# Two transformer layers with attention and routed experts: projections by four batches, routing inside the attention loop, one block

## The chip, the cores and the metric

The kernel runs on one core of one Trainium2 chip. The metric is the device time of one execution in microseconds. The core's engines run side by side and meet at semaphores: TensorE (PE) for matrix products, VectorE (DVE), ScalarE (ACT), GpSimd (POOL), and SyncE (SP), which here only issues DMAs.

## The reference

There are 32 batches of 128 tokens of 128 numbers, `x`, and as many context tokens, `ctx`. Two layers follow each other, each of cross attention and of a routed feed-forward part, both with a residual:

```python
x = x + L0_xattn(_layernorm(x), ctx, ctx, ...)
x = x + L0_ffn(_layernorm(x), ...)
x = x + L1_xattn(_layernorm(x), ctx, ctx, ...)
x = x + L1_ffn(_layernorm(x), ...)

# attention: q = x Wq^T + bq, k, v alike; 16 heads of 8 numbers
probs = softmax(q k^T * scale); out = (probs v) Wo^T + bo
# experts: softmax over 8 gate logits, the two largest kept and divided by their sum
h = silu((x Wg^T + bg) * (x Wu^T + bu))      # layer 0, width 408
h = silu(x W1^T) * (x W3^T)                  # layer 1, width 256
y = sum over the two chosen experts of weight * (h Wdown^T + b)
```

The context is the same in both layers. The precision asked for is that of float32.

## The kernel before

The kernel is a sequence of blocks, each with one stream of instructions per engine, and a barrier between blocks: constants, then for each layer `attention`, `route`, `experts` and `combine`. X, all tokens, stays in SBUF.

*attention* (L147) goes over 32 batches in a software pipeline: `pipeline` (L216) writes out the first and the last steps and keeps a hardware loop of four steps between. In step n PE transposes the tokens and the context of batch n+2 and projects them (`project`, L315: four fp32 matmuls of 128 columns each for q and for k, into four groups of four heads, each head in a slot of 32 rows), computes the scores of batch n in fp32r (`scores`, L328) and the transposed scores of batch n-2 (L337), weighs the values of n-2 (L347), and transposes and projects the outputs of n-3. An fp32 product is made from fp32r parts: high and low parts of q and k stand in separate rows of a slot. ACT adds the bias (L453), POOL multiplies by a row mask (L301, L305) and DVE subtracts (L517, L551). For the second operand the rows must be spread block-diagonally over four heads; SP does this with four DMAs each for keys (`KB`) and queries (`QB`) of every batch (`spread`, L254). DVE takes the row maximum of the scores (L498), writes it in two parts into NM, and PE's transposition of NM (L371) is added to the queries, so that the exponentials (L444, ACT) are taken of shifted scores. At the head of the block SP issues the prefetch of all expert weights ahead of the first `spread`.

*route* (L572) normalises all 32 batches, computes the gate logits, and then runs one chain of operations on DVE over all batches at once: softmax, the two largest, the count of earlier tokens of the same expert (`earlier`, PE at L687), slots, and a table of which token stands in which slot, made by 64 matmuls of one-hot matrices (AT_LO, AT_HI, WHO; L695). The slots are sorted by expert and padded to tiles of 128 rows: 72 tiles. Normalised rows go to DRAM (`xn_rows`). Here the weights are split as well: w_high by ACT (L708), w_low by POOL (L653).

*experts* (L845) goes over 72 tiles. POOL gathers 128 rows by an indirect DMA (L910) and scatters 128 result rows (L915). PE transposes the rows, multiplies high and low parts by the tile's expert (three fp32r matmuls each for two matrices, L950), transposes the hidden numbers (L972) and multiplies them by `dw` (L965). The expert's number is read by PE from `expert_of` for each tile (`expert`, L936), in layer 0 by DVE too.

*combine* (L1051) loads the two result rows of each token in four quarters (L1072), scales and adds them.

## Time and profile before

| | |
|---|---|
| median of 2 runs | 1261.38 us (1261.26 and 1261.5) |
| profiled execution, span | 1260.7 us, 26108 instructions |
| PE, weight loads | 916.6 us (73%), 720.8 us (57%) |
| DVE | 786.5 us (62%) |
| ACT | 603.8 us (48%) |
| POOL | 560.8 us (44%) |
| mean granted clock of PE | 0.860 |

Busy shares are means over stages with very different limits; the page's 40 slices show them:

```profile
PE   2029999999860299999941899999994426777780
DVE  4018888888559766666636788888885592222224
ACT  2006767777512055555533567777762213444443
POOL 7003333333133766666726333333323166777770
PEclk9559999999955599999975899999996557999995
```

Each digit is the busy share of a slice of 31.5 us in tenths. The two layers are seen one after the other: attention (PE at 9), routing (PE at 0 to 4), experts.

### The profile page before, as it was taken

How to read it: one execution, taken by the hardware profiler on the slowest of the kernel's cores; microseconds unless marked ns; L12 is line 12 of the kernel's file. 1: busy time of each engine (PE TensorE's matmuls, PEld its weight loads, DVE VectorE, ACT ScalarE, POOL GpSimd, SP SyncE). 2: the span in 40 equal slices, each digit the busy share in tenths (PEclk: the TensorE clock that was granted, in tenths of full speed). 3: DMA queues.
4: the chain of work that ended last, by engine and by line, in shares of the span. 5: the costliest groups of instructions: out<-in, count | busy, mean ns of one | idle time of the engine just before them, and what ended most of it. 6: DMA issues, size and time to landing. Idle time of an engine off the chain costs nothing. (4 is left out here: it accounts for less than half of the span.)

```text
span 1260.7 us, 26108 instructions
## 1 busy us (share of the span) xinstructions
PE 916.6 (73%) x7176; PEld 720.8 (57%) x7177; DVE 786.5 (62%) x1728; ACT 603.8 (48%) x1628; POOL 560.8 (44%) x563
## 2 busy tenths in 40 slices
PE   2029999999860299999941899999994426777780
PEld 2016777777460298888941677777763425666660
DVE  4018888888559766666636788888885592222224
ACT  2006767777512055555533567777762213444443
POOL 7003333333133766666726333333323166777770
PEclk9559999999955599999975899999996557999995
DMA  6103333333240011111136333333332001111117
GB/s 214 36 30 76 77 75 75 77 75 73 47 173 0 6 43 47 47 48 46 46 99 188 68 77 77 75 77 75 77 62 63 12 1 40 53 50 52 50 50 206
DMA packets 129524, 87.12 MB, mean 69 GB/s; under 512 B 15969, under 2 KB 123489, under 8 KB 128609
## 3 DMA queue, kind: packets, MB, share of 16 engines
q1 hardware_dynamic: 120264, 67.68, 22.1%
q0 software_dynamic: 9216, 18.89, 5.0%
q8 instruction: 22, 0.36, 0.1%
q14 instruction: 22, 0.18, 0.1%
HBM read 37.23 MB, written 15.73 MB: 42 GB/s over the span
## 5 line engine op out<-in xcount | busy, mean ns | idle before, releaser
L498 DVE TENSOR_REDUCE MX_L<-bank 128x4 f32<-128x512 f32 x256 | 170.1, 685 | 67.6 <-PE bank L328 64.4
L301 POOL TENSOR_TENSOR HK_L<-ZK_L,k_low_L 128x512 fp32r<-128x512 f32 x64 | 66.5, 1040 | 289.0 <-ACT ZK_L L453 289.0
L915 POOL DMA_INDIRECT results<-Y_F,index x144 | 142.0, 986 | 73.6 <-ACT Y_F L998 47.9
L444 ACT ACTIVATE E_L<-bank 128x512 f32<-128x512 f32 x256 | 147.2, 600 | 47.8 <-PE bank L337 42.7
L910 POOL DMA_INDIRECT XG_F<-xn_rows,index x144 | 141.9, 985 | 44.1 <-issue 30.5
L328 PE MATMUL bank<-KB_L,QS_L 128*128 128x512 f32 x256 | 105.1, 451 | 61.1 <-DMA KB_L<-KS_L 58.7
L965 PE MATMUL bank<-dw_L,HT_F 102*128 (+2 forms) x864 | 128.4, 285 | 18.8 <-issue 15.2
L965 PEld LDWEIGHTS bank<-dw_L,HT_F 102*128 102x128 f32 (+2 forms) x864 | 108.4, 192 | 37.5 <-issue 34.7
L1022 DVE TENSOR_TENSOR XL_F<-bank,XH_F 128x128 fp32r<-128x128 f32 x144 | 41.2, 286 | 138.3 <-ACT XH_F L987 138.3
L950 PE MATMUL bank<-w_high_L,XH_F 128*128 x288 | 106.9, 371 | 21.7 <-issue 16.7
L337 PE MATMUL bank<-QB_L,KS_L 128*128 128x512 f32 x256 | 112.7, 441 | 4.6 <-DMA QB_L<-QA_L 4.5
L305 POOL TENSOR_TENSOR HQ_L<-ZQ_L,q_low_L 128x512 fp32r<-128x512 f32 x64 | 67.4, 1054 | 92.9 <-ACT ZQ_L L453 92.7
L987 ACT ACTIVATE XH_F<-bank 128x128 fp32r<-128x128 f32 x144 | 40.0, 278 | 140.2 <-PE bank L956 139.4
L347 PE MATMUL bank<-E_L,VA_L 128*32 128x128 f32 x2048 | 107.0, 284 | 0.0
L453 ACT ACTIVATE ZQ_L<-bank,bq_L 128x128 f32<-128x128 f32 x256 | 73.2, 369 | 61.9 <-PE bank L317 61.9
L453 ACT ACTIVATE ZK_L<-bank,bk_L 128x128 f32<-128x128 f32 x256 | 73.3, 369 | 49.2 <-PE bank L317 49.2
L950 PE MATMUL bank<-w_low_L,XH_F 128*128 x288 | 92.5, 321 | 0.0
L950 PE MATMUL bank<-w_high_L,XL_F 128*128 x288 | 92.3, 320 | 0.0
L328 PEld LDWEIGHTS bank<-KB_L,QS_L 128*128 128x128 f32 x256 | 44.8, 195 | 73.6 <-issue 73.2
L1034 DVE TENSOR_TENSOR GS_F<-bank,bias_L 128x408 f32<-128x408 f32 x72 | 42.0, 583 | 68.4 <-PE bank L950 68.3
L950 PEld LDWEIGHTS bank<-w_high_L,XH_F 128*128 128x128 f32 x288 | 55.8, 194 | 42.6 <-issue 41.8
L317 PE MATMUL bank<-XCT_L,wq_L 128*128 128x128 f32 x512 | 78.2, 299 | 0.0
(169 smaller groups left out, 2089.9 us busy)
## 6 DMA issues: line engine op xcount, KB each, us to landing
KB_L<-KS_L SPq DMA_DIRECT2D x256, 64.0 KB, 2.0
QB_L<-QA_L SPq DMA_DIRECT2D x256, 64.0 KB, 2.0
R_C<-results SPq DMA_DIRECT2D x16, 512.0 KB, 7.3
C_L<-in_ctx SPq DMA_DIRECT2D x32, 128.0 KB, 2.2
xn_rows<-XN_R SPq DMA_DIRECT2D x16, 256.0 KB, 2.4
bias_L<-in_L_biasB SPq DMA_DIRECT2D x1, 3264.0 KB
XG_F<-xn_rows,index POOLq DMA_INDIRECT x144, 2.5
results<-Y_F,index POOLq DMA_INDIRECT x144, 2.3
```

The costliest lines, as they stand in the source:

```text
L305: nc.gpsimd.tensor_tensor(HQ[:, p, :, :], ZQ[:, p, :, :], q_low[:].unsqueeze(2).to_broadcast([P, GROUPS, P]), ALU.mult).then_inc(hq_ready, 1)
L317: mm = nc.tensor.matmul(bank[:, P * g:P * g + P], w[:, g, :], x, start=True, stop=True)
L328: nc.tensor.matmul(bank_s[g % 2][:], QS[:, r, g, :], KB[:, r % 2, g, :, :], start=True, stop=True).then_inc(s_done, 1)
L337: nc.tensor.matmul(bank_st[g % 2][:], KS[:, (r + 2) % 4, g, :], QB[:, r % 2, g, :, :], start=True, stop=True).then_inc(st_done, 1)
L347: mm = nc.tensor.matmul(bank_o[SLOT * i:SLOT * i + SLOT, P * g:P * g + P], VA[:, (r + 2) % 4, QUADS * g + i, :], E[:, g, i, :], start=True ...
L444: nc.scalar.activation(E[:, g, :, :], by_head(bank_st[g % 2][:]), ACT.Exp, scale=scale).then_inc(exp_done, 1)
L453: ins = nc.scalar.activation(Z[:, u, g, :], bank[:, P * g:P * g + P], ACT.Identity, bias=b[:, g:g + 1])
L498: nc.vector.tensor_reduce(MX[:, p, QUADS * g:QUADS * g + QUADS], by_head(bank_s[g % 2][:]), AX_X, ALU.max).then_inc(max_done, 1)
L910: pool.indirect_dma_start(XG[:, n % 4, :], None, xn_rows, bass.IndirectOffsetOnAxis(index[:, 0, n:n + 1], 0)).then_inc(xg_in[n % 4], 16)
L915: pool.indirect_dma_start(results, bass.IndirectOffsetOnAxis(index[:, 1, n:n + 1], 0), Y[:, n % 4, :], None).then_inc(y_out[n % 4], 16)
L950: mm = nc.tensor.matmul(bank[:, 0:W], x[:, r, :], w[:, i, e, :], start=(k == 0), stop=(k == 2))
L965: mm = nc.tensor.matmul(bank_y[u][:, 0:D], HT[0:K, u, j, :], dw[0:K, e, j, :], start=(j == 0), stop=(j == tiles - 1))
```

## The change

Nearly all of the program is rewritten; the mathematics is the same. In one block, without barriers and without hardware loops, each engine runs the streams of attention 0, experts 0, attention 1, experts 1 and the last combination.

- *Projections by four batches (a chunk).* Keys and queries are one fp32 matmul of 512 columns each, with 128 dense rows (16 heads of 8). The high part is ACT's, the low part one DVE operation on the bank. They go to DRAM and come back in 97 rows: KC (keys) and QD (queries, block-diagonal), by wide DMAs. The context is transposed once and kept (CT) for both layers.
- *Scores* use high parts only, in tiles of 32 rows: QH against KHD, the keys multiplied by a head mask (POOL, ACT for the first chunk). The maximum serves only as the shift: it is transposed as 16 rows (MT) and written by a DMA (`store_shift`) as the 97th row of QD.
- *Values* are weighed in pairs that add up in one bank (slots of 16), so that the sums need two transposes instead of four.
- *Routing inside attention.* The gate is folded into the output projection (136 columns), so that the logits come with the residual. `Pick` handles groups of four batches, and of two from batch 16 on, spread over steps; counting runs on with CARRY. POOL scatters each batch's normalised rows at once into `sorted_rows`, a region per expert; the one-hot tables are gone. Softmax and weights are computed later, in the expert loop's step 8.
- *Experts.* SP loads 128 consecutive rows by a plain DMA at a start read from a table; the row carries its token number, from which DVE computes the index for the scatter. PE reads one packed number for eight tiles.
- *Weights.* w_low is loaded in eight pieces by POOL's queue in steps 6 to 20, bias in step 32, dw in step 35; splits run in the tail (ACT and DVE). Layer 1's small weights are loaded during the experts of layer 0.
- *Combination of layer 0* is done in the first twelve steps of attention 1, two batches per step.

The diff, cut to its core:

```diff
+PICKS = tuple(range(PICK * k, PICK * k + PICK) for k in range(4)) + (range(16, 18), range(18, 20), range(20, 22), range(22, 24), range(24, 26), range(26, 28), range(28, 30), range(30, 32))
...
+            STEPS = range(B + 8)
...
+                def store_shift(b):
+                    sp.wait_ge(mt_ready, b + 1)
...
+                    sp.dma_start(row.rearrange("p g i k -> p (g i) k").bitcast(F32), MT[:, b % 2, :].bitcast(F32)).then_inc(shift_in[b % 2], 16)
...
+                    for choice in range(2):
+                        pool.indirect_dma_start(sorted_rows[layer], bass.IndirectOffsetOnAxis(IDX[:, choice, b:b + 1], 0),
+                                                XN2[:, b, :], None).then_inc(scattered, 16)
...
+                def keys(c):
...
+                    nc.tensor.matmul(bank_k(c)[:], wk[:].rearrange("p h d -> p (h d)"), CT[:, CHUNK * c:CHUNK * c + CHUNK, :],
+                                     start=True, stop=True).then_inc(k_done, 1)
...
+                def scores(n, pair):
...
+                    for g in (2 * pair, 2 * pair + 1):
+                        rows = slice(SLOT * g, SLOT * g + SLOT)
+                        nc.tensor.matmul(bank_s[g % 2][:], QH[rows, c % 2, tokens], KHD[rows, c % 2, :, tokens],
+                                         start=True, stop=True).then_inc(s_done, 1)
...
+                def weigh(m, g):
+                    f, e = g // 2, g % 2
+                    for i in range(QUADS):
+                        mm = nc.tensor.matmul(bank_o[SLOT * i:SLOT * i + SLOT, P * f:P * f + P],
+                                              VA[:, m // CHUNK % 2, m % CHUNK, QUADS * g + i, :], E[:, g, i, :],
+                                              start=(e == 0), stop=(e == 1))
...
+                for n in STEPS:
+                    c, r = n // CHUNK + 1, n % CHUNK
...
+                    if n <= B:
+                        need(pe, max_done, 4 * n)
...
+                    if n >= 4:
+                        need(pe, exp_done, 4 * min(n - 3, B))
+                    if mid:
+                        scores(n, 0)
+                    if back:
+                        transposed_scores(n - 3, 0)
...
+                    if sums:
+                        weigh(n - 4, 2)
+                        weigh(n - 4, 3)
...
+                    if mid:
+                        pe.wait_ge(max_done, 4 * n + 2)
+                    if back:
+                        pe.wait_ge(exp_done, 4 * (n - 3) + 2)
+                    if mid:
+                        scores(n, 1)
+                    if back:
+                        transposed_scores(n - 3, 1)
...
+                    if mid:
+                        maximum(n, 0)
+                        maximum(n, 1)
...
+                    for pick in fourth:
...
+                        pick.own_slots()
+                        pick.slot_sums()
+                        pick.slot_numbers()
+                        pick.first_slots()
+                    for pick in first:
+                        pick.scaled()
...
+                    if layer == 1 and n < 12:
+                        combine(n + 4)
+                        dve.wait_ge(combined, n + 5)
+                        statistics(range(2 * n + 8, 2 * n + 10))
...
+                for n in range(S):
+                    at = sp.value_load(start_of[0:1, n:n + 1], min_val=0, max_val=EXPERTS * REGION + EXPERTS * P - P)
+                    need(sp, t_done, n - 3)
+                    need(sp, index_ready, n - 3)
+                    sp.dma_start(XG[:, n % 4, :], sorted_rows[layer][bass.ds(at, P), :]).then_inc(xg_in[n % 4], 16)
...
-                        def expert(n):
-                            return pe.value_load(expert_of[0:1, bass.ds(n, 1)], min_val=0, max_val=EXPERTS - 1)
...
+                def expert(n):
+                    k, j = n // PACK, n % PACK
+                    if j == 0:
+                        packs[0] = pe.value_load(packed_of[0:1, k:k + 1], min_val=0, max_val=EXPERTS ** PACK - 1)
+                    return (packs[0] >> (3 * j)) & (EXPERTS - 1)
```

A step of each engine is ordered by hand. PE begins step n when all four maxima of batch n-1 and all four exponentials of step n-1 are done, and its second half when the first two of each of this step are. On DVE the residual and the low parts stand between the second and the third maximum, the picks after the fourth. In layer 0 the picks have an operation more, the gate's bias.

## Rows read from the trace of the kernel before

**Rows 1.** Windows: us, busy PE, PEld, DVE, ACT, POOL (count), clock, DMA share, GB/s

```profile
0.00:17.30 17.30, 0.04 (x1) 0.08 (x3) 10.30 (x41) 0.00 (x0) 13.67 (x21) 1.00 0.90 253
17.30:87.70 70.40, 7.95 (x38) 6.78 (x39) 2.54 (x5) 6.63 (x19) 10.44 (x11) 0.57 0.17 64
87.70:345.40 257.70, 247.37 (x2234) 175.07 (x2234) 210.20 (x441) 171.63 (x462) 76.39 (x92) 0.98 0.34 70
345.40:436.20 90.80, 29.68 (x164) 27.92 (x164) 70.22 (x127) 15.16 (x12) 41.88 (x22) 0.52 0.17 60
436.20:651.90 215.70, 200.71 (x1368) 183.83 (x1368) 130.95 (x288) 115.62 (x289) 143.11 (x144) 0.97 0.14 44
651.90:699.50 47.60, 8.89 (x38) 7.85 (x38) 25.53 (x80) 13.98 (x46) 19.91 (x17) 0.50 0.63 183
...
1041.40:1236.70 195.30, 145.29 (x936) 116.74 (x936) 49.92 (x144) 83.57 (x289) 140.73 (x144) 0.95 0.17 49
1236.70:1260.70 24.00, 0.00 (x0) 0.00 (x0) 13.39 (x36) 9.78 (x32) 0.00 (x0) 0.50 1.00 262
```

**Rows 2.** Timeline of PE in a steady attention step: start us, us, what

```profile
201.44 1.16 PE L317 MATMUL bank<-XCT_L,wq_L 128*128 128x128 f32 x8
202.53 0.43 PE L347 MATMUL bank<-E_L,VA_L 128*32 128x128 f32 x8
202.89 0.74 PE L328 MATMUL bank<-KB_L,QS_L 128*128 128x512 f32 x2
...
205.58 0.39 PE L328 MATMUL bank<-KB_L,QS_L 128*128 128x512 f32 x1
205.81 0.40 PE L337 MATMUL bank<-QB_L,KS_L 128*128 128x512 f32 x1
```

**Rows 3.** Groups of instructions by line: count, busy us, mean ns, idle before

```profile
L498 DVE TENSOR_REDUCE MX_L<-bank 128x4 f32<-128x512 f32 x256 | 170.1, 685 | 67.6 <-PE bank L328 64.4
L444 ACT ACTIVATE E_L<-bank 128x512 f32<-128x512 f32 x256 | 147.2, 600 | 47.8 <-PE bank L337 42.7
L563 DVE TENSOR_TENSOR X<-bank,XB_L 128x128 f32 (+1 forms) x64 | 18.7, 292 | 21.7 <-PE bank L420 20.9
```

**Rows 4.** Timeline of SP's queue: loads of KB_L early and steady

```profile
25.18 55.67 SPq L258 DMA_DIRECT2D KB_L<-KS_L  x8
...
203.75 2.54 SPq L258 DMA_DIRECT2D KB_L<-KS_L  x4
```

**Rows 5.** Timeline of DVE, then of POOL, in the first routing stage

```profile
386.14 7.03 DVE L774 COPY PR_R<-T_R 128x256 f32<-128x256 f32 x1
393.20 0.43 DVE L775 TENSOR_TENSOR T_R<-T_R,LG_R 128x256 f32<-128x256 f32 x1
393.54 0.18 DVE L776 TENSOR_TENSOR R_R<-V_R 128x32 f32<-128x32 f32 x1
393.76 0.18 DVE L778 TENSOR_SCALAR R_R<-R_R 128x32 f32<-128x32 f32 x1
...
385.77 7.25 POOL L653 TENSOR_TENSOR w_low_L<-w_low_L,w_high_L 128x3264 fp32r<-128x3264 f32 x1 [20.19 <-ACT w_high_L L708]
```

**Rows 6.** POOL's group; expert loop, layer 1, by time; a wait in layer 0

```profile
L301 POOL TENSOR_TENSOR HK_L<-ZK_L,k_low_L 128x512 fp32r<-128x512 f32 x64 | 66.5, 1040 | 289.0 <-ACT ZK_L L453 289.0
...
1055.51 0.27 PE L956 MATMUL bank<-ident,XG_F 128*128 128x128 f32 x1
...
1057.23 0.27 PE L956 MATMUL bank<-ident,XG_F 128*128 128x128 f32 x1
...
1102.53 0.97 POOL L910 DMA_INDIRECT XG_F<-xn_rows,index  x1 [0.30 <-issue]
...
1103.80 0.99 POOL L915 DMA_INDIRECT results<-Y_F,index  x1 [0.30 <-issue]
...
PEld bank L965 <- issue: 9.9, 30, 0.4
```

**Rows 7.** DMA queue of instructions, from the page: packets, MB, share

```profile
q8 instruction: 22, 0.36, 0.1%
```

2257 lines of the change are left out of this document (1388 added, 869 removed).

## The prediction

> **What bounds the kernel now.** I read the windows by stage first [rows 1]; two of the ten, the second attention loop and its routing, repeat those shown and are left out. The ten add up to the span of 1260.7 us, and the reader is to see how unlike they are: the two attention loops take 257.7 and 257.5 us with PE busy 96% of the time, the two expert loops 215.7 and 195.3 us, and the other 334.5 us (start 17.3, a stretch of 70.4, routing 90.8 and 84.4, hand-over 47.6, end 24.0) have PE nearly idle and the clock granted at about half. So there are three kinds of time: loops bound by one engine, routing bound by a chain on DVE, and plain waits.
>
> *Attention loops.* 257.5 us for 32 batches and a drain of three is about 7.8 us a batch at the steady state. The page's engines say PE, and the order of PE's matmuls in one batch [rows 2] gives the pace at which they start, which I use instead of the busy means: eight half-passes of one fp32 projection 1.09 us (0.136 each), one group of weighed values 0.36 us, a 512-column fp32r matmul 0.23 us. DVE's groups [rows 3] are the second load: four maxima of 0.685 us are 2.74 us of a batch.
>
> *The 70.4 us.* SP's eight loads of KB_L take 55.67 us of issue where four take 2.54 us later [rows 4]: they stand behind the prefetch of all expert weights (4.9 MB), and PE is busy for 8 us of that window.
>
> *Routing.* DVE's chain of small operations on all 32 batches at once [rows 5]. The steps are short (0.18 us of work, a new one each 0.22 us for 32 columns), but a few last 7 us: the COPY at 386.14 ends with POOL's operation of 7.25 us beside it.
>
> *Experts.* Layer 0: 72 tiles in 215.7 us with PE busy 200.7 us, so PE-bound. In layer 1 PE is busy 145.3 of 195.3 us. POOL there issues a gather and a scatter per tile, 0.97 and 0.99 us [rows 6], with 0.30 us of issue before each: 2.56 us a tile, 184 us for 72 tiles. POOL is the bound. At the loop's beginning, where gathers ran ahead, two tiles follow each other in 1.72 us on PE [rows 6].
>
> **The change, part by part.** The sum is made against the profiled 1260.7 us; the median of the runs shown is 1261.38 us, 0.7 us more, which I add at the end.
>
> *Start.* Before, the first transpose came at 17.3 us, after statistics of 32 batches. Now four batches suffice (28 x 0.29 us = 8 us less of DVE), but scores(0, 0) also waits for a chunk's projections, QL and the values, where the old kernel needed some 10 us from transpose to its KB loads. I take 16 us.
>
> *The stall of 70.4 us.* Gone: w_low comes in eight pieces on POOL's queue from step 6 to step 20, bias at step 32 and dw at step 35, when the tail of seven steps covers them. bias and dw are 4.9 MB; at the 262 GB/s of the last window [rows 1] that is 19 us, under a tail of about 33 us; without that cover the experts would start up to 19 us later.
>
> *An attention step.* PE, for one batch [rows 2]: scores 4 x 0.23, transposed scores 4 x 0.23, values 4 x 0.36, four single transposes at most 4 x 0.136, output projection 0.3; and a quarter of what is now done once for four batches: keys and queries as one 512-column fp32 matmul each (bounds: twice 0.23 and the eight half-passes' 1.09; I take 0.9, nearer to the latter, since it is the same columns), values 1.09, eight transposes 0.9, logits (eight half-passes of few columns) up to 1.09: 4.9/4 = 1.2. Sum 5.3; some 0.4 for changes between tile shapes (the old loop's parts, counted in the same way, add up to about 7.4 of its 7.8): 5.7 us.
> DVE [rows 3]: maxima 2.74; residual, reciprocal, outputs and statistics 4 x 0.28 (residual's 0.29 is the row); moments 0.2 (not in the trace; between 0.18 and 0.29); low parts of K and Q 0.69 x 2/4 = 0.35, logits 0.05: 4.4. Gone from DVE are KS, QS, QA and NM; V's copy is now ACT's. New are the picks, some 20 chained operations of 16 or 32 columns per group at 0.22 [rows 5]: 4.4 us a group, so 1.1 us a step for groups of four (steps 10 to 23) and 2.1 us for pairs (24 to 31). DVE therefore wants 4.4 us in steps 0 to 9, 5.5 in 10 to 23 and 6.5 in 24 to 31; in layer 1 the combination of layer 0 adds four operations of 128 columns, two statistics and part of an aggregation, 2.0 us in each of the first twelve steps.
> ACT has 4 x 0.6 of exponentials [rows 3] and some 2.2 of copies, 4.6. POOL has two scatters of 1.29 with their issue and KHD, a 512-column product, 1.04 [rows 6]; with 1.5 more for XB and the powers (between none and two such products) 5.1. SP issues about 21 DMAs in four steps at 0.63 (2.54/4 [rows 4]), 3.3 us a step.
> PE and DVE are thus nearly equal, and PE starts a step only after the last maximum *and* the last exponential of the step before. I add 8 to 10% for that where the old loop lost 5%: 6.3 us in the middle, 7.0 with pairs, 4.5 while the pipeline fills. Layer 0: 6 x 4.5 + 4 x 6.2 + 14 x 6.4 + 8 x 7.0 = 198 us. Layer 1: 6 x 6.0 + 4 x 7.0 + 2 x 8.0 + 12 x 6.4 + 8 x 6.9 = 212 us.
>
> *Tail and tables.* Steps 32 to 39 hold no scores. They have the last picks (4.4 us a pair, some four pairs), the drain of three batches and half of the low parts of the weights; bounds are 2.2 us a step (18 us of picks alone) and a full step. I take 4.1 us, between them: 33 us in layer 0, 31 in layer 1. Then 17 chained table operations, at most 576 columns (0.43 us for 256 [rows 5], so 0.2 to 0.9 each): 6 us. Four scatters of 1.29 run beside them. Two more low parts, and the first gather and split before the first expert matmul: 6 us in layer 0, 3 in layer 1. Together 45 and 40 us, in place of 90.8 and 84.4 us plus the loops' drains. AT_HI, AT_LO, WHO, 64 bf16 matmuls and the long COPY and casts go.
>
> *Experts.* Same matmuls. Layer 0: PE's 200.7 us are 2.79 a tile. In 65 tiles PE's weight load sat idle 9.9 us before L965, and less before L950, where the expert's number is fetched [rows 6]: 0.15 us a tile and something more. One fetch in eight tiles leaves 2.6: 187 + 4 for the drain and the last landing = 191 us. Layer 1: POOL keeps the scatter only, 1.29 us a tile, and PE's 1.72 becomes the bound; I take 1.8: 130 + 5 filling + 4 for the last scatter = 139 us. DVE's new index operation (one column; under the 0.18 of 32 columns) and SP's gather lie beside PE.
>
> *Hand-over.* No block boundaries; keys of layer 1 come from the kept CT before the results land. What is left in series: the last scatter's issue and landing and a first load, 7; eight operations of DVE for four batches, 2.3; statistics and deviation, 3.7; normalisation, transposes, queries at half clock and copies, 7: 20 us in place of 47.6 (bounds: DVE's own 6 and the old 47.6).
>
> *End.* 4 MB in and 2 MB out at the same rate: 24 us, as before.
>
> Sum: 16 + 198 + 45 + 191 + 20 + 212 + 40 + 139 + 24 = 885 us, and 0.7 around it: **886 us**.
>
> **Two rules weighed.** [Rows 5] show a DVE operation stretched to the length of POOL's beside it. The Trainium skill, "SBUF — State Buffer", section "Who interferes with whom", says that DVE's two-port operations and its operations with two SBUF inputs exclude POOL's reads; by that rule picks and POOL's KHD products hold each other up, up to 1.04 us each time, and this speaks against the change. The trace agrees for the COPY. [Rows 2] show that score matmuls of 128 rows start 0.23 us apart. 
>
> **Rivals.** *A: the hand-offs set the step.* Each step has two rounds PE to DVE to PE and PE to ACT to PE; if those, with DVE held up by POOL as at 386.14, cost the 7.8 us of now, 64 steps cost 1.5 us more each: 886 + 96 = 982. For it: three engines are within 20% of each other. Against it: work stands between the rounds in every program. Chance 0.22.
> *B: side by side.* Score pairs on separate row groups save 0.46 us of PE a step, and the pick operations hide in DVE's waits: steps of 5.4, tails of 3.3: 886 - 58 - 13 = 815. Chance 0.15.
> *C: layer 1's experts do not speed up.* The gather moves from POOL to SP, which must read an address from a table for each tile. If that and the issue take over 1.8 us, the ring of four sets the pace and the packed numbers do nothing: at 2.56 us a tile, 886 + 55 = 941. SP's plain issues take 0.63 [rows 4]; a table read isn't in the trace. Chance 0.08.
> *D: slower than before.* All loops are now unrolled, so every instruction is fetched once. The fuller instruction queue moved 0.36 MB in 22 packets [rows 7]; attention wrote out 17 steps and experts 20, where 40 and 76 are now, so some three times as many: 66. To cost the 375 us forecast as gain, each would have to stall its engine for 5.7 us; the 22 took 0.1% of 16 engines' span, 20 us, under 1 us each, and no wait in the trace points to them. Chance 0.02.
>
> **How the numbers follow.** Forecast 0.50 (840 to 930 us: a step 0.5 us either way is 32, tails and hand-over 10 more), A 0.22, B 0.15, C 0.08, D 0.02, and 0.03 for gains of another size, a third of it within 2%. The range for 8 in 10 reaches into B and A: 815 to 970 us. A measurement tells about 2% from no change, 25 us here; only D and that hundredth are not faster by more: faster 0.97, same 0.01, slower 0.02.
>
> **What would show it.** No PE gap over 10 us before the first scores; steps 10 to 23 near 6.3 us, read from the starts of the 64 x 4 maxima, with DVE over 85% busy; the last maximum to the first expert matmul about 45 us; layer 1's tiles 1.8 us apart with POOL under 75%; from last expert tile to next scores 20 us. I am wrong if DVE's small operations average over 0.3 us, if PE waits for SP's shift or QD loads, or if exponentials wait for PE in every step.

## The result, and the profile after

The changed kernel takes **848.69 us** (median of two runs, 845.18 and 852.2) where the kernel before took 1261.38: 0.6726 of its time, 95% interval 0.666 to 0.6793. On another chip it took 841.91 us in four runs (837.44 to 844.26) against 1262.31, 0.6656 (0.6632 to 0.668); this second measurement, `a_same` below, is the yardstick of the experiments. Ratios leave disturbed runs out, so they need not be the quotient of the two medians. Forecast were 886 us and 815 to 970.

The windows of the profiled execution after (span 850.5 us), cut as in [rows 1]. Columns: stretch, us, busy PE, PEld, DVE, ACT, POOL with counts, granted clock, DMA share, GB/s. The lines are: start; first steps and the rest of layer 0's attention loop (to the end of step 31, 3 us after the last score matmul); tail and tables; experts; hand-over; the same four of layer 1; end; and last a steady piece of attention, steps 11 to 20.

```profile
0.00:16.10 16.10, 6.67 (x22) 4.57 (x22) 7.76 (x19) 5.98 (x11) 8.40 (x17) 1.00 0.72 206
16.10:51.50 35.40, 31.68 (x135) 17.92 (x135) 20.13 (x59) 11.57 (x28) 16.86 (x43) 0.52 0.71 198
51.50:207.50 156.00, 144.38 (x1424) 89.84 (x1423) 129.86 (x423) 109.54 (x271) 96.28 (x120) 0.97 0.65 181
207.50:254.60 47.10, 16.26 (x171) 10.50 (x167) 35.09 (x148) 19.07 (x38) 28.70 (x33) 0.64 0.51 154
254.60:444.00 189.40, 187.49 (x1366) 182.73 (x1366) 145.71 (x363) 115.00 (x286) 69.49 (x72) 0.99 0.20 55
444.00:462.00 18.00, 5.44 (x19) 3.24 (x18) 13.80 (x43) 9.36 (x13) 6.97 (x9) 0.68 0.40 117
462.00:513.70 51.70, 47.89 (x229) 26.86 (x229) 34.20 (x96) 20.74 (x49) 13.29 (x18) 0.52 0.57 169
513.70:661.00 147.30, 132.75 (x1299) 81.76 (x1299) 129.65 (x430) 97.96 (x245) 92.17 (x116) 0.96 0.59 164
661.00:705.60 44.60, 16.42 (x175) 10.57 (x167) 31.39 (x144) 17.27 (x38) 26.44 (x33) 0.65 0.29 73
705.60:824.30 118.70, 114.08 (x934) 110.64 (x934) 59.48 (x220) 77.83 (x287) 68.03 (x71) 0.97 0.30 80
824.30:850.50 26.20, 0.00 (x0) 0.00 (x0) 13.39 (x36) 9.80 (x33) 0.96 (x1) 0.53 0.79 245
...
85.50:142.70 57.20, 53.86 (x536) 33.66 (x536) 49.17 (x161) 41.22 (x104) 34.96 (x44) 1.00 0.70 197
```

The reader is to see three things. The stretch of 70.4 us with idle engines [rows 1] is gone, and with it the 90.8 us of routing: what stands between attention and experts is 47.1 us. Layer 1's experts went from 195.3 to 118.7 us with PE now at 96%. And each attention loop has two parts: some 35 and 52 us in which PE is busy nine tenths of the time at a granted clock of 0.52, so nearly always at the lower of its two levels (1.2 GHz), and after that the loop at 0.97 and 0.96.

The groups of the page that answer to [rows 3 and 6] (count, then busy us, mean ns, idle before and its main releaser):

```profile
L1018 DVE TENSOR_REDUCE MX_L<-bank 128x4 f32<-128x512 f32 x256 | 164.3, 683 | 59.2 <-PE bank L646 58.2
...
L541 POOL DMA_INDIRECT sorted_rows<-XN,IDX_L x128 | 129.5, 1012 | 42.0 <-issue 31.9
...
L646 PE MATMUL bank<-BIG 32*128 32x512 f32 x256 | 72.1, 555 | 30.9 <-DVE MX_L L1018 17.1
```

The maximum costs what it did (683 ns against 685). The score matmuls are 256 of 555 ns, 142 us of durations in 72.1 us of busy time: two at a time.

Where the attention loops' time went can be read off PE, which is their bound before and almost so after. Sum the distance from each matmul's start to the next one's, with PE's waits taken off. A batch before (150 to 300 us) takes 7.79 us, 0.08 of it waiting; a step after (steps 14 to 17 of layer 0) takes 5.56 us, 0.17 of it waiting. The projections of keys and queries fell from 1.87 to 0.52 us a batch, both kinds of scores with the transposition of the maxima from 2.83 to 2.11, the weighed values from 1.41 to 1.20. In layer 1's experts before, from 1080 to 1200 us, POOL waits for anything other than its own 0.30 us of issue only 2.4 us in all, so its gather and scatter were the bound; of the two only the scatter is left to it. No run took back these parts one at a time; the experiments below test the stall, the expert numbers and what bounds the new loops.

The terms of the forecast against this trace, in us:

| term | forecast | measured |
|---|---|---|
| start to first scores | 16 | 16.1 |
| attention, layer 0 | 198 | 191.4 |
| tail, tables, first expert matmul | 45 | 47.1 |
| experts, layer 0, and hand-over | 191 + 20 | 207.4 |
| attention, layer 1 | 212 | 199.0 |
| tail and tables, layer 1 | 40 | 44.6 |
| experts, layer 1, and end | 139 + 24 | 118.7 + 26.2 |
| sum | 885 | 850.5 |

### The profile page after: what moved, and what is told of

Same layout as the page of the kernel before. It is cut to its first block, busy times and chain, and to the rows that moved or that the text cites. A ratio compares the mean times of both kernels' runs of the same rounds, so it can differ in the third digit from the quotient of the medians.

```text
span 850.5 us, 21337 instructions
## 1 busy us (share of the span) xinstructions
PE 703.1 (83%) x5758; PEld 538.6 (63%) x5758; DVE 620.5 (73%) x1975; ACT 494.1 (58%) x1297; POOL 427.6 (50%) x531
## 4 chain that ended last, share of the span: by engine, by line
PE 68%; DVE 13%; issue 7%; POOL 5%; ACT 4%; DMA 3%; ACTq 1%; SPq 0%; DVEq 0%; POOLq 0%
PE bank L1464 16%; PE bank L1479 11%; PE bank L660 7%; PE bank L646 6%; PE bank L667 6%; PE bank L1486 5%; DVE MX_L L1018 4%; POOL sorted_rows L541 4%; PE bank L629 2%; PE bank L616 2%; PE bank L1470 2%; PE bank L688 2%; PE bank L635 2%; ACT E_L L861 2%; PE bank L624 1%
## 5 line engine op out<-in xcount | busy, mean ns | idle before, releaser
L1431 POOL DMA_INDIRECT results<-Y_F,index x144 | 139.3, 968 | 184.3 <-ACT Y_F L1512 143.8
L541 POOL DMA_INDIRECT sorted_rows<-XN,IDX_L x128 | 129.5, 1012 | 42.0 <-issue 31.9
L660 PE MATMUL bank<-QD,KC 97*128 97x512 f32 x256 | 103.5, 489 | 1.8 <-ACT E_L L861 1.3
L646 PE MATMUL bank<-BIG 32*128 32x512 f32 x256 | 72.1, 555 | 30.9 <-DVE MX_L L1018 17.1
L549 POOL TENSOR_TENSOR BIG<-BIG,head_mask 128x512 fp32r<-128x512 f32 (+1 forms) x43 | 57.6, 1341 | 53.7 <-issue 46.3
L1517 ACT ACTIVATE HT_F<-bank 102x512 f32<-102x512 f32 (+1 forms) x144 | 70.9, 492 | 12.7 <-PE bank L1486 12.7
L1486 PE MATMUL bank<-ident,H_F 128*102 128x128 f32 (+1 forms) x432 | 71.4, 274 | 1.1 <-DVE H_F L1565 1.1
L1552 DVE TENSOR_TENSOR GS_F<-bank,bias 128x408 f32<-128x408 f32 x72 | 41.9, 583 | 38.1 <-PE bank L1464 37.4
L1512 ACT ACTIVATE Y_F<-bank 128x128 f32<-128x128 f32 x144 | 40.0, 278 | 48.7 <-PE bank L1479 48.5
L660 PEld LDWEIGHTS bank<-QD,KC 97*128 97x128 f32 x256 | 42.2, 207 | 37.0 <-issue 33.2
L667 PEld LDWEIGHTS bank<-E_L,VA_L 128*32 128x32 f32 x2048 | 52.0, 116 | 20.2 <-issue 14.1
```

Source lines behind the costliest of these rows:

```text
L541: pool.indirect_dma_start(sorted_rows[layer], bass.IndirectOffsetOnAxis(IDX[:, choice, b:b + 1], 0), XN2[:, b, :], None).then_inc(scattere ...
L549: nc.gpsimd.tensor_tensor(KHD[:, c % 2, quads, :], KH[:, c % 2, :].bitcast(F32).unsqueeze(1).to_broadcast([P, size, NT]), head_mask[:, qua ...
L646: nc.tensor.matmul(bank_s[g % 2][:], QH[rows, c % 2, tokens], KHD[rows, c % 2, :, tokens], start=True, stop=True).then_inc(s_done, 1)
L660: nc.tensor.matmul(bank_st[g % 2][:], KC[:, c % 2, g, P * (m % CHUNK):P * (m % CHUNK) + P], QD[:, h % 2, g, :, P * (m % 2):P * (m % 2) + P ...
L667: mm = nc.tensor.matmul(bank_o[SLOT * i:SLOT * i + SLOT, P * f:P * f + P], VA[:, m // CHUNK % 2, m % CHUNK, QUADS * g + i, :], E[:, g, i, ...
L1431: pool.indirect_dma_start(results[layer], bass.IndirectOffsetOnAxis(index[:, n:n + 1], 0), Y[:, n % 4, :], None).then_inc(y_out[n % 4], 16)
```

## The experiments

Milestones of the profiled executions, in us: A is first to last score matmul, T last scores to first expert matmul, E first to last tile of the experts, H last tile to the next layer's scores. They show in which stage an edit acted; `after` is the first profile.

| run | A0 | T0 | E0 | H | A1 | T1 | E1 | span |
|---|---|---|---|---|---|---|---|---|
| after | 188.2 | 50.3 | 183.4 | 24.0 | 195.9 | 47.8 | 114.7 | 850.5 |
| a_same | 187.9 | 49.0 | 183.4 | 23.9 | 190.4 | 46.7 | 115.0 | 842.5 |
| a_dw1 | 188.0 | 89.6 | 183.4 | 24.0 | 197.5 | 47.2 | 114.9 | 891.4 |
| a_fetch | 187.8 | 48.8 | 184.3 | 23.9 | 199.3 | 46.9 | 128.3 | 865.5 |
| a_apart | 227.6 | 49.0 | 183.4 | 24.6 | 238.3 | 46.3 | 113.3 | 928.4 |
| a_pe | 193.4 | 49.9 | 183.4 | 23.9 | 193.4 | 47.4 | 115.4 | 852.6 |
| a_dve | 206.3 | 49.7 | 183.5 | 24.0 | 202.6 | 50.2 | 113.4 | 875.3 |
| a_warm | 188.1 | 49.8 | 183.4 | 24.0 | 204.8 | 46.6 | 113.0 | 855.4 |
| a_warm2 | 185.1 | 51.0 | 183.2 | 25.7 | 199.3 | 48.9 | 112.9 | 852.7 |
| a_pool | 188.0 | 53.6 | 183.9 | 24.0 | 199.1 | 51.4 | 114.6 | 861.5 |
| a_fours | 181.4 | 55.6 | 183.7 | 24.0 | 183.0 | 52.4 | 115.7 | 841.6 |
| a_mixed | 179.2 | 53.1 | 183.5 | 23.9 | 194.6 | 51.2 | 115.3 | 847.2 |

**The yardstick.** The changed kernel, word for word.

> The changed kernel once more, word for word, as the yardstick for its variants. Both theories on every variant are told against this run: about 849 us, 0.673 of the kernel before, steady attention step 5.55 us, tiles of the experts 2.56 us in layer 0 and 1.54 us in layer 1.

Measured: 841.91 us. Between it and the first profile all stages agree within 1.3 us but layer 1's attention, 190.4 us here and 195.9 there; the granted clock rose at 495 us here and at 512 there. That term is the noise of this kernel, and the reason why single stages are compared below. The totals of two measurements of one kernel, 848.69 and 841.91 us, differ by 7 us as well, so a difference of that size between two variants' totals says little.

### What the 70.4-us stall was

The forecast put it down to 4.9 MB of prefetch. The DMA share speaks against that: it is 0.17 in the stall [rows 1], not near 1. The first experiment changes only the shape of one load in the kernel *before* (in both layers, but only layer 0's has 103 partitions; layer 1's has 128):

```diff
-  (dw[:], t[f"L{layer}_downT"], params_read)])
+  (dw[0:96], t[f"L{layer}_downT"][0:96], params_read),
+  (dw[96:KD], t[f"L{layer}_downT"][96:KD], params_read)])
```

> The kernel before with one thing changed: the down weights of layer 0 (1648 KB over 103 partitions) are loaded by two transfers, partitions 0 to 95 and 96 to 102, and not by one. Theory 'one DMA engine': the 70.4-us stall [rows 1] is that one transfer on a single DMA engine, which the DMA share of 0.10 to 0.17 and the 34 to 39 GB/s in it speak for; then the 55.67 us of the first loads of KB_L fall to 5 to 15 us and the run ends 40 to 55 us earlier, at 1206 to 1221 us (0.957 to 0.968). Theory 'bytes', that of the prediction (4.9 MB of prefetch ahead of what attention needs): the bytes are the same, so nothing moves, 1255 to 1267 us.

Measured: **1207.86 us** (1206.82 to 1209.53), 0.957 (0.9555 to 0.9586), 54 us less with the same bytes. Before, windows inside the stall:

```profile
35.00:45.00 10.00, 0.00 (x0) 0.00 (x0) 0.00 (x0) 0.00 (x0) 0.00 (x0) 0.50 0.10 34
45.00:55.00 10.00, 0.00 (x0) 0.00 (x0) 0.00 (x0) 0.00 (x0) 0.00 (x0) 0.50 0.12 39
```

With the load in two parts, SP's queue at the place of [rows 4], and two windows:

```profile
25.17 9.05 SPq L258 DMA_DIRECT2D KB_L<-KS_L  x8
...
17.30:33.00 15.70, 8.86 (x38) 7.60 (x38) 2.54 (x5) 6.63 (x19) 10.70 (x11) 0.99 0.94 267
33.00:38.00 5.00, 4.10 (x13) 3.16 (x14) 2.87 (x5) 0.38 (x1) 0.00 (x0) 0.50 0.34 77
```

55.67 us of issue became 9.05, and the DMAs ran at a share of 0.94 and 267 GB/s where before they stood at 34 to 39. The first score matmul starts at 33.38 us and not at 87.70, which is the whole gain within 1 us. The bytes have a price too, but a small one: eight loads of KB_L take 9.05 us behind the prefetch, twice four take 5.08 later [rows 4]. Then the same the other way round, in the changed kernel: its split undone, in layer 0 alone.

```diff
-  for part in (slice(0, 96), slice(96, KD)):
+  for part in ((slice(0, KD),) if layer == 0 else (slice(0, 96), slice(96, KD))):
```

> The changed kernel with the down weights of layer 0 loaded by one transfer over all 103 partitions, as before had it, at the same place after the last attention step. Theory 'one DMA engine': issued at about 212 us and landing 55 to 65 us later, near 270 us, where the experts otherwise start at 254.6 us: they start 15 to 25 us late, and the run takes 12 to 25 us longer (0.683 to 0.693). Theory 'bytes': 1.65 MB at the 200 GB/s and more of the other stages takes 8 us, hidden before the experts; within 3 us of the unchanged run.

Measured: **893.03 us** (890.52 to 894.69), 0.707 (0.7053 to 0.7088): 51 us more. The chain that ended last, and two windows:

```profile
247.52 41.52 DMA sorted_rows<-pad_rows
289.83 1.80 DMA XG_F<-sorted_rows
...
245.00:285.00 40.00, 0.00 (x0) 0.00 (x0) 5.02 (x11) 0.44 (x1) 2.48 (x3) 0.50 0.12 38
...
260.00:285.00 25.00, 0.00 (x0) 0.00 (x0) 0.00 (x0) 0.00 (x0) 0.00 (x0) 0.50 0.06 27
```

The load was issued at 219.6 us; a small store of padding rows, issued after it, was held until 289.0, 69.5 us after. The experts start 41 us late (T0 in the table), and 7 us more lie in layer 1's attention, whose scatter is of that size. The direction was expected; the size was not, because the estimate counted from 55.67 us and not from the whole 70 us for which everything behind the load waits. Both runs agree: a transfer over 103 partitions, alone, stops the others for some 55 to 70 us, and the two-part form is worth over 50 us in either kernel. Size is not the reason: in the kernel before, each half of w_low (1632 KB over 128 partitions), issued within 1 us ahead of the 1648 KB of dw, landed after 6.7 and 10.2 us. The packets in the trace show the load on one engine. Its 103 packets of 16 KB start 0.61 us apart and last 0.61 us each, none beside another, from 22.87 to 86.08 us in the kernel before and from 220.86 to 287.87 us here, and where nothing else runs (last window) the share is 0.06, one of 16. In two parts they lie beside each other, in the median 0.06 us apart. The Trainium skill, "DMA: Bandwidth & Descriptors", section "Why a DMA increments its semaphore by 16 and not by 1", states why: the number of DMA engines is the largest one up to 16 that divides the outer dimension of both sides, so 127 partitions (and by that rule the prime 103) all go to one engine, and 96 to 16. The trace agrees, with the share of 0.06.

### What the packed expert numbers are worth

```diff
-  k, j = n // PACK, n % PACK
-  if j == 0:
-      packs[0] = pe.value_load(packed_of[0:1, k:k + 1], ...)
-  return (packs[0] >> (3 * j)) & (EXPERTS - 1)
+  return pe.value_load(expert_of[0:1, n:n + 1], min_val=0, max_val=EXPERTS - 1)
```

> The changed kernel with TensorE fetching one expert number a tile from the table, and not eight packed ones every eighth tile. Theory: a fetch costs what every eighth tile of layer 1 shows now, 1.95 against 1.49 us, 0.46 us, so 64 more of them make 29 us at most; the lower bound is the old tile of 1.72 us against 1.49, 15 us. Layer 0, whose tiles of 2.56 us show no step at the fetch: 0 to 2 us. Sum: 15 to 31 us longer, about 864 to 880 us (0.685 to 0.698). Rival 'the fetch also counts in layer 0': 30 to 60 us longer. Rival 'it was DVE or the slot wait, not the fetch, that the packed table relieved': within 5 us of the unchanged run.

Measured: 869.73 us (859.11 to 872.72). The median lies in the range and the fastest run below it; the table of stages shows that only 13.3 us are the fetch's (E1, 115.0 to 128.3), less than the 15 of the lower bound. E0 is 0.9 us longer, and 8.9 are A1's scatter. First matmul of each of three tiles of layer 1 with a fetch per tile:

```profile
747.24 0.38 PE L1461 MATMUL bank<-w_high_L,XH_F 128*128 x1
...
748.96 0.38 PE L1461 MATMUL bank<-w_high_L,XH_F 128*128 x1
...
750.68 0.38 PE L1461 MATMUL bank<-w_high_L,XH_F 128*128 x1
```

and the same in the changed kernel:

```profile
748.41 0.37 PE L1464 MATMUL bank<-w_high_L,XH_F 128*128 x1
...
749.89 0.37 PE L1464 MATMUL bank<-w_high_L,XH_F 128*128 x1
...
751.40 0.37 PE L1464 MATMUL bank<-w_high_L,XH_F 128*128 x1
```

1.72 us a tile against 1.49 (medians of all tiles 1.74 and 1.50; every eighth tile of the changed kernel, the one with the fetch, takes 1.9 to 2.0). The 1.72 is the old fast pair of [rows 6], so the fetch was very likely inside it. In layer 0 a tile is 2.56 us either way. One fetch a tile costs 0.23 us where tiles are short and nothing where they are long.

### What sets an attention step

Steady steps of layer 0, from one first score matmul to the next (steps 14 to 17): 6.26, 5.18, 5.65 and 5.15 us, 5.56 in the mean, with PE busy 94% and DVE 86% in the last window above. In steps 10 to 31 of the first profile (79 to 205 us) PE waits 9.7 us: 3.5 for maxima, 3.2 for exponentials, 2.4 for the picks' counts, 0.6 for nothing that shows. Three runs each change one thing. First the order of PE's matmuls:

```diff
-  if mid:  scores(n, 0)
-  if back: transposed_scores(n - 3, 0)
+  for k in range(2):
+      if mid:  scores(n, 0, (k,))
+      if back: transposed_scores(n - 3, 0, (k,))
```

and the same for the second pair.

> The changed kernel with the same matmuls in another order: scores of a head group, transposed scores of a group, scores of the next group, and so on, so that two score matmuls on different 32-row tiles are never neighbours in TensorE's queue. Theory 'side by side': a pair now takes the time of one (0.50 us for two, 72 us busy for 256 matmuls of 555 ns each); apart each takes its own 0.2 us more, twice a step: the steady step goes from 5.55 to 5.8 to 6.0 us, 14 to 28 us on 64 steps, 856 to 872 us. Rival: columns set TensorE's time whatever the neighbours: step within 0.1 us, 838 to 848 us.

Measured: **921.11 us** (917.11 to 930.16), 0.7286 (0.7255 to 0.7318), 79 us more, three times the upper figure. PE's timeline, where S and T alternate:

```profile
110.46 0.50 PE L646 MATMUL bank<-BIG 32*128 32x512 f32 x1
110.88 0.51 PE L660 MATMUL bank<-QD,KC 97*128 97x512 f32 x1
111.32 0.50 PE L646 MATMUL bank<-BIG 32*128 32x512 f32 x1
111.75 0.50 PE L660 MATMUL bank<-QD,KC 97*128 97x512 f32 x1
112.09 0.27 PE L673 MATMUL bank<-ident,MX_L 128*16 128x128 f32 x1
```

and in `a_same`, where like stands beside like:

```profile
108.89 0.50 PE L646 MATMUL bank<-BIG 32*128 32x512 f32 x2 [0.23 <-issue]
109.33 0.73 PE L660 MATMUL bank<-QD,KC 97*128 97x512 f32 x2
109.89 0.27 PE L673 MATMUL bank<-ident,MX_L 128*16 128x128 f32 x1
```

The two scores of a pair (S) start within 4 ns of each other, and the next transposed score (T) starts 0.43 us after them, as it does after one score alone: the second is free. The Trainium skill, "TensorEngine Tiling (Array Packing)", section "Tiling Modes", says that different tiles work independently, and the trace agrees. The other part is the order. In `a_same` a T behind a T starts 0.34 us later and the next 128-row matmul 0.23 us after that; in `a_apart` T behind S and S behind T both start 0.43 us later. Four matmuls take 1.63 us (110.46 to 112.09) and not 1.00 (108.89 to 109.89), twice a step. Of the 0.63 us, some 0.2 are the columns of the second score; the rest are the two further changes between a 32-row and a 97-row matmul, so 0.2 us each, an estimate from these distances. Not all of it lengthens the step: late steps of layer 1 went to 6.45 us (eight half steps from 655.36 to 681.16 us), 0.9 more. That is 57 us on 64 steps; the rest of the longer loops is more time at the lower clock (mean 0.842 against 0.883).

```diff
+  for again in range(2 if g == 1 else 1):      # transposed scores of group 1 twice
       mm = nc.tensor.matmul(bank_st[g % 2][:], KC[...], QD[...], start=True, stop=True)
   ...
```

> The changed kernel with one matmul more an attention step: the transposed scores of group 1 (97 rows, 512 columns) are computed twice into the same bank. Theory 'TensorE's queue sets the steady step' (busy 53.9 of 57.2 us): its whole 0.2 to 0.25 us appears in each step: 5.55 to 5.75 or 5.8 us, 13 to 16 us in all, 855 to 862 us. Rival 'VectorE or the hand-offs set it': under 0.1 us a step, within 5 us of the unchanged 842 us.

Measured: 855.58 us (849.48 to 859.57), 0.6776 (0.6737 to 0.6814). In the range, but by luck: less than half of the mechanism shows. Steps 14 to 17 are 6.50, 5.32, 5.88 and 5.15, so 0.24, 0.14, 0.23 and 0 us more, where 0.23 was added. Over steps 14 to 21 it is 0.11 us a step in layer 0 (46.2 against 45.35 us) and 0.05 in layer 1 (45.4 against 45.0). PE is the nearest bound of a steady step, but half and more of an added matmul goes into its waits. Of the 10 us between the two profiled executions, 4.1 are the first ten steps of layer 0, where the clock was at 0.50 until 61 us and not until 51, and 2.5 are steps 10 to 23 of layer 1, where step 12 took 8.70 us for 5.79.

```diff
+  if mid:
+      V.tensor_reduce(extra[:], ones[:].unsqueeze(1).to_broadcast([P, 4, P]), AX_X, ALU.max)
```

> The changed kernel with one VectorE reduction more an attention step, of the size of a maximum (128x4 from 128x512, 0.65 us, SBUF operands), after that step's last other operation on attention. VectorE is busy 49.2 of 57.2 us, 4.8 us of a step of 5.55, so it has 0.78 us of slack in all. Theory 'TensorE sets the step': most of it goes into that slack: 5.55 to at most 5.75 us, 0 to 13 us in all, 842 to 855 us. Theory of the prediction's sum 'VectorE is near the bound': 0.4 to 0.65 us a step, 25 to 42 us, 867 to 884 us.

Measured: **876.78 us** (869.96 to 879.74), 0.6935 (0.6897 to 0.6972). By the total, "VectorE is near the bound" wins. The trace says otherwise for the steady steps: steps 14 to 21 take 45.8 us in all where `a_same` takes 45.35, so the 0.65 us more of DVE a step cost 0.05. The 35 us come in a few places: 12.4 in the first ten steps of the two layers, 15.5 in steps 24 to 30, 4 in the tails. Windows of `a_dve` in layer 0:

```profile
170.00:182.00 12.00, 10.19 (x78) 5.62 (x76) 11.42 (x38) 6.92 (x17) 7.40 (x8) 0.75 0.67 186
182.00:205.00 23.00, 22.75 (x159) 14.23 (x157) 15.05 (x53) 11.09 (x28) 10.36 (x14) 0.61 0.28 76
```

and of `a_same`:

```profile
170.00:182.00 12.00, 11.26 (x116) 7.11 (x113) 11.38 (x42) 8.53 (x21) 9.03 (x12) 1.00 0.51 148
182.00:205.00 23.00, 19.25 (x179) 11.68 (x178) 19.68 (x79) 12.38 (x32) 17.98 (x22) 0.85 0.54 140
```

Where picks by pairs already fill DVE (95% busy in both), PE waits a little more, the granted clock falls, and the next three steps take 8.58, 10.79 and 9.01 us where they took 5.15, 6.26 and 5.89. So added DVE work costs nothing in steps 10 to 23. In the steps of the pairs it is not free: DVE has no slack there, and `a_fours` below, which takes DVE operations away from them, shortens steps 27 to 29 by 1.2 us at an unchanged clock and the whole loop by 6.4. How much of the 11.4 us that `a_dve` loses in steps 24 to 30 of layer 0 is DVE's own time and how much the lower clock's is not separated, and that PE's waits lose the clock is argued from these windows; no run changed the waits alone at this place.

### Filling PE's waits

Two tries at keeping the clock in the first steps. The first adds three matmuls of 512 columns, read by nobody, in each of the steps 0 to 2:

```diff
+  if n < 3:
+      if n == 0: pe.wait_ge(kl_ready, 1)
+      for k in range(3):
+          nc.tensor.matmul(bank_st[0][:], QH[:, 0, 0:P], QH[:, 0, :], start=True, stop=True)
```

> The changed kernel with nine matmuls more a layer, whose result nobody reads: three of 128 rows and 512 columns in each of the steps 0 to 2, where TensorE waits for the maxima. In those first steps the granted clock is 0.50 for 20 to 45 us a layer, though TensorE is busy 90% of it; before it rises matmuls take twice their time, and runs of one and the same kernel differ by the step at which it rises. Theory 'activity of the full array': the filler brings the clock up, or keeps it, from step 0 or 1 on; the first eight steps of a layer then take 3 to 8 us less in layer 0 and 5 to 12 in layer 1: 822 to 836 us. Rival 'the 32-row matmuls of the scores do not hold the clock, whatever comes before': it falls again after step 2 and the filler costs 2 to 6 us: 842 to 850 us.

Measured: 860.94 us (857.17 to 863.27), 0.6827 (0.6809 to 0.6844). The rival's mechanism, but slower than either figure. The clock stayed at 1.00 until 26 us, wavered, and was at 0.50 from 33; the first two steps gained 2.2 us, the fifth and sixth lost as much, and A1 was 14 us longer. The second fills with small matmuls before both waits of steps 0 to 2 and at the start of step 3, and adds 26 of them before the experts:

```diff
+  def fill(k):
+      for i in range(k):
+          nc.tensor.matmul(bank_st[0][:, 0:P], ident[:], ones[:], start=True, stop=True)
...
+  if n == 0: pe.wait_ge(kl_ready, 1)
+  if n in (0, 1, 2, 3): fill(12 if n == 3 else 8)      # before the wait for max_done
+  if n in (0, 1, 2): fill(8)                           # before the second wait
```

> The changed kernel with more matmuls whose result nobody reads (identity by ones, 128 rows, 128 columns): eight before each of the two waits of the steps 0 to 2 and twelve at the start of step 3 of both attention layers, and 26 when the tables are ready, ahead of the first tile of the experts. The first filler held the clock at 1.00 until 26 us and lost it between 28 and 36 us, where TensorE waited 1.38 and 1.30 us for maxima. Theory 'idle waits lose the clock, and no attention step under the lower clock brings it back soon': with the wait of step 3 filled too the clock stays through the early steps of layer 0: first to last scores 188 to 177 to 182 us; layer 1 190 to 182 to 188 us; the experts' first tiles at the upper clock give 1 to 2 us in layer 0 and 3 to 4 in layer 1. In all 820 to 835 us. Rival: the clock falls in step 3 or 4 all the same: attention as long as with the first filler, 188 and 205 us, and only the 4 to 6 us of the experts: 845 to 860 us.

Measured: 854.58 us (854.29 to 860.29), 0.6782 (0.6763 to 0.6801), no better than the kernel without. Its windows, to be laid beside the second line of the first table and beside layer 1:

```profile
16.10:51.50 35.40, 33.21 (x269) 24.98 (x268) 22.51 (x64) 15.25 (x38) 20.09 (x46) 1.00 0.72 200
...
490.00:520.00 30.00, 28.52 (x183) 16.84 (x181) 20.61 (x62) 13.60 (x33) 5.85 (x7) 0.60 0.59 164
```

In layer 0 the clock was held: 1.00 in place of 0.52. The gain was only 3 us: the fillers cost 2.2 us in steps 0 to 2, and the five steps after them took 5.4 less. In layer 1 it was held too, until about 495 us, and then fell; A1 is 199.3 us. The same pattern (steps 6 and 7 at 10.8 and 8.8 to 9.0 us, 12 and 13 at 9.3 to 9.5 and 8.2) stands in `a_dw1`, `a_fetch` and `a_pool`, which have no filler but whose clock also rose early. `a_same`, whose steps 4 and 5 took 8.7 and 5.9 us where those took 5.2 to 5.7 and 6.3 to 7.8, passes steps 6 and 7 in 6.3 and 6.1. So in these four runs an early rise in layer 1 was paid back later. A late rise is no guarantee either: the first profile, with 9.1 and 7.8 us in steps 4 and 5, takes 9.9 us for step 6. Why the clock falls just there is open. E1 is 2.1 us shorter than in `a_same`, but it is 113.0 to 113.4 us in `a_warm`, `a_dve` and `a_apart` too, which have no matmuls added there, so the 26 are not shown to have bought anything; T1 is 2.2 us longer. Those ahead of step 0 cost 1.8 in H.

### What sets the tail

```diff
+  for k in range(2 if n in (33, 34, 35, 36, 37) else 0):
+      nc.gpsimd.tensor_tensor(extra[...], ones[:, 0:2], minus_half[:, 0:2], ALU.pow)
```

> The changed kernel with ten small GpSimd operations more a layer (a power of 128x2, 0.72 us with 0.08 between), two in each of the steps 33 to 37, 7.5 us in all, none of them read by anyone. GpSimd waits 6 us between 208 and 222 us and then goes without a gap. Theory 'its scatters set the tail': those of the steps 35 to 37 appear whole, those of 33 and 34 hardly: last scores to first expert matmul 49 to 53.5 to 56 us, 9 to 14 us in both layers, 851 to 856 us. Rival 'the picks or the tables on VectorE set it': under 2 us a layer, 842 to 846 us.

Measured: 857.32 us (851.09 to 863.27), 0.6772 (0.6745 to 0.6799). T0 and T1 are 4.6 and 4.7 us longer, A0 is unchanged. In the trace the ten operations are 0.67 us from one to the next and not 0.8, so about seven of them appear whole; six were expected. GpSimd's scatters set the tail. A1's scatter, 8.7 us in the profiled execution, is what carries the total past the forecast.

```diff
-  PICKS = ... range(0, 4) to range(12, 16) by fours, then pairs to range(30, 32)
+  PICKS = tuple(range(PICK * k, PICK * k + PICK) for k in range(8))
```

with `made_at` and `scattered_at` set to where the fours allow.

> The changed kernel with the late batches (16 to 31) picked by fours, as the first sixteen are, and not by pairs; their normalization and scatters come where the fours allow. Theory 'GpSimd's scatters set the tail': after the last pick 8 scatters of 1.27 us are left and not 4, so the experts start 4 to 6 us later than the 49 us from the last scores to the first expert matmul, in both layers; the other 56 small VectorE operations saved (0.18 us each) shorten nothing: 8 to 12 us longer in all, 850 to 856 us. Rival 'VectorE's picks set the tail': 64 operations less, 4 us less a layer at most: 834 to 842 us.

Measured: 847.79 us (843.53 to 851.5), 0.6723 (0.6707 to 0.6739). Neither figure: A0 + T0 is 237.0 against 236.9 us, A1 + T1 235.4 against 237.2. Without the pairs' small operations the last scores come 6.4 us earlier in layer 0, and the eight scatters left after the last pick give it back; POOL's last scatter ends at the same time, 245.7 and 245.8 us. By the stages the pairs bring nothing. The total speaks mildly for them (0.6723 against 0.6656, intervals apart, but 0.6726 for the first measurement of the changed kernel), and the profiled execution was the fastest of the four, so a few us either way stay open. Last, fours to batch 23 and pairs after:

> The changed kernel with fours up to batch 23 and pairs only for the last eight batches. With fours throughout, the last score matmul came at 197 us and not 204 (less small VectorE work in steps 28 to 31), but GpSimd still had eight scatters to issue after the last pick and ended at 245.7 us, as with pairs (245.8). Theory 'GpSimd's scatters set the tail, and when they may begin': with the early end of the fours and the early picks of the pairs its queue runs without a gap from 220 us and ends at 242 to 244 us: 2 to 4 us less a layer, 834 to 840 us. Rival: the scatters that are held back by the picks of 20 to 23 (step 32) decide, whatever comes after: within 1 us a layer, 841 to 848 us.

Measured: 847.62 us (838.1 to 853.65), 0.6658 (0.6634 to 0.6682), no different from the changed kernel. From step 26 to the first expert matmul it takes 80.8 and 78.7 us where `a_same` takes 82.5 and 80.4, 1.7 us less a layer and not the forecast 2 to 4; but the first profile of the unchanged kernel takes 84.2 and 81.0, so the gain is no larger than the difference between two executions of one kernel, and is not shown. POOL's queue runs without a wait but its own issue to its last operation:

```profile
238.89 0.96 POOL L541 DMA_INDIRECT sorted_rows<-XN,IDX_L  x1 [0.30 <-issue]
240.16 0.96 POOL L541 DMA_INDIRECT sorted_rows<-XN,IDX_L  x1 [0.30 <-issue]
241.11 0.98 POOL L1426 MEMSET HT_F<- 128x1024 f32 x1
```

## Why the prediction was right, and which steps were not

The time fell inside the range and 37 us (4%) below the forecast. That it came so near is in part luck: the first steps and the tails were taken too low by 23 us, the rest of the attention loops and layer 1's experts too high by 56. By the prediction's own steps:

- **The stall** was counted as gone, rightly, for a wrong reason. "Behind the prefetch of all expert weights (4.9 MB)" is refuted: the form of one load costs 54 us, the bytes some 4. What made the stall go away is two slices in a line that the prediction mentions only as "dw at step 35". With the load whole, the cover of 33 us for "up to 19 us" would not have held: 41 us more.
- **An attention step**, forecast 6.4 us with fours and 7.0 with pairs, is 5.7 in the mean of steps 10 to 23 and 6.0 with pairs (steps 24 to 31). The larger of PE and DVE was taken to be PE in the middle (5.7 us, and 10% on top; the text says 6.3, the sum takes 6.4) and DVE with pairs (6.5, and 8%). All of these were too high. PE's matmuls, from start to start, take 5.4 us: the weighed values 1.20 where 1.44 were counted, and scores and transposed scores 2.00 where 1.84 and a share of the 0.4 for changes of shape were. PE waits 0.2 to 0.3 us a step where 0.6 was added. DVE is busy 4.8 us a step in the middle and 5.2 with pairs, where 5.5 and 6.5 were counted. So DVE's work was over-sized, and the surcharge with it.
- **Rival B** has its mechanism but not its saving. The reading of 0.23 us a score in the prediction is the distance from a score to a transposed score; two scores in a row stand 0.34 us apart in the kernel before. Now two start together, but the change of shape behind them costs 0.2 us, and the four scores of a step take 0.86 us where 0.92 were counted: 0.06 saved, and not 0.46. Steps of 5.4 and the sum of 815 did not come about.
- **The first steps** were taken at 4.5 us (layer 0) and 6 to 8 (layer 1), with the clock assumed up. Steps 0 to 9 took 63 us in layer 0 where 52 were forecast, and 69 for 64 in layer 1. The clock is only a part of that: `a_warm2`, whose clock stayed up, takes 59.8 us for them, 57.6 without its fillers' 2.2, so about 5.5 of the 11 us are the clock's, and as much is there with the clock up: the steps are longer than 4.5 us at either clock. Against that steps 10 to 23 took 80 for 90, and the pairs' steps 48 for 56. The terms of 198 and 212 us are thus each a loss and two gains.
- **Tail and tables**: 45 and 40 forecast, 47.1 and 44.6 measured, by another mechanism. DVE's picks and tables were the sum, "four scatters beside them"; in truth 20 scatters of layer 0 are issued after the end of step 31, each 0.97 us and 0.30 of issue. DVE's table of starts is ready at 246.36 us, 0.9 us before the last scatter's end on POOL and 2.9 before its landing. `a_pool` shows the same. The chain of the profile after:

```profile
232.61 1.85 POOL sorted_rows L541
238.35 2.52 POOL sorted_rows L541
246.28 2.99 DMA sorted_rows<-XN,IDX_L
250.05 1.92 DMA XG_F<-sorted_rows
254.62 2.40 PE bank L1464 x6
```

  The two long scatters stand beside DVE's splits of the weights (231.79 and 238.19, 1.83 us each, both inputs in SBUF), and each ends 0.84 or 0.85 us after its split does; one of 1.67 us in layer 1 (690.68) ends 0.83 us after its own. Scatters that began before a split keep their 0.96. So a scatter begun beside a split waits for its end. Here the rule weighed in the prediction ("SBUF — State Buffer", "Who interferes with whom", the Trainium skill) bears on the path, 2.4 us in layer 0. The same section infers that such an operation leaves the making of descriptors alone; these three scatters speak against that. The rule also holds for the picks: the cast of the slot numbers for four batches takes 0.19 us at 102.83 and 1.30 at 125.06, where a KHD product is beside it and the cast ends with it. The group of eight has a mean of 1029 ns:

```profile
L1196 DVE CAST IDX_L<-SL_L 128x8 int32<-128x8 f32 x8 | 8.2, 1029 | 0.3
```

  That is 1.1 us once in four steps on an engine with 0.8 us of slack a step: right in size, and without an effect on the time that shows in steps 10 to 23.
- **Experts**: layer 0 forecast 2.6 us a tile, measured 2.56, but not because of the fetch, as argued; `a_fetch` leaves it unchanged. The trace of the kernel before has the answer in part: one tile in four already took 2.56 us and the other three 2.8 to 2.95, in a hardware loop of four steps. So the 0.24 us gone in the mean are something that three of the four steps had and the written-out loop has not; which instruction of theirs it was stays open. Layer 1 was taken at 1.8 us "PE's bound"; the old 1.72 most likely held one fetch, and without it PE needs 1.49. That is 22 us, the largest single error. Rival C is refuted: SP's gathers, with an address read each, keep up at 1.49 us a tile.
- **Start, hand-over, end** came as forecast within 2.2 us, with one landing booked under experts and not under end.
- **Rival A** (hand-offs at 7.8 us a step) and **D** (fetching of unrolled code) did not show: the instruction queues moved 0.87 and 0.49 MB in 53 and 60 packets, where 66 were guessed for one queue, and neither PE nor DVE has a gap over 1 us for which the profile names no other engine or transfer.

## What to carry to other kernels

Read a stall's DMA share before its bytes: here a share of 0.06 to 0.12 with everything waiting was one transfer on one DMA engine, and what helped was to cut it at 96 of its 103 partitions; moved to another place and left whole it cost 51 us again. When a bound is read from an old "fast pair", ask what else that pair contains. On a kernel whose clock rises and falls at another step from run to run, compare stages of the trace and not totals, and compare two profiles of the same kernel first: here one stage alone differs by 5.5 us between them, and an edit that cost 0.05 us a steady step made the whole 35 us longer.

## What the runs showed of the hardware

- A transfer of 1648 KB over 103 partitions went as 103 packets of 16 KB one after another, 0.61 us each, at a DMA share of 0.06 where nothing else ran, and held up unrelated transfers: eight loads for 55.67 us, and a store until 69.5 us after the load's issue. As 96 and 7 partitions the packets lay beside each other, and the eight loads took 9.05 us.
- Two 32-row matmuls of 512 columns on different rows start together, and the next matmul starts 0.43 us later, as after one. A change between a 32-row and a 97-row matmul costs some 0.2 us, an estimate from distances of 0.43 us against 0.23 and 0.34.
- A read of a register from a table by PE costs 0.23 us between short tiles (1.49 to 1.72 us) and nothing between long ones (2.56).
- The clock was at its lower level for 34 us of layer 0's first steps, with PE busy nine tenths of them, and for 20 us of layer 1's with PE busy throughout (window below). After the first expert matmul at 254.6 us it was back at the upper level from 259.3 us.

```profile
490.00:510.00 20.00, 19.95 (x121) 11.43 (x114) 11.27 (x28) 8.71 (x22) 5.53 (x7) 0.50 0.53 154
```

- A scatter of 0.97 us took 1.85, 2.52 and 1.67 us where it began beside a DVE operation of 1.83, 1.83 and 1.20 us with both inputs in SBUF, and ended 0.83 to 0.85 us after it.
